# A fused attention and mixture-of-experts kernel: the passage from the last batch into the loop over tiles, in another order

## The chip, the cores and the metric

The kernel runs on one core of one Trainium2 chip. The metric is device time in microseconds of one launch, as the median of three runs. A core has five engines that run their own instruction streams and meet by semaphores: PE (matrix products), DVE (VectorE), ACT (ScalarE), POOL (GpSimd) and SP (which here only starts transfers and waits). The profile has one execution of the program; its times below are counted from the start of its span.

## The reference

The input is x and ctx of shape (4, 512, 256). First comes an attention by correlation, then a mixture of four experts of which each token takes two:

```
x = x + xattn(layernorm(x), ctx)         # per batch: corr of Q and K by FFT, top 6 lags, softmax,
                                         # V rolled by the lags and summed, times wo
xf = layernorm(x)                        # 2048 rows of 256
logits = xf @ wr + br;  top 2 of 4 -> softmax -> gates
h = gelu(xf @ w1[e] + b1[e]);  y[e] = h @ w2[e] + b2[e]          # H = 1024
c[e] = gelu(b1[e]) @ w2[e] + b2[e]
x = x + sum over the 2 chosen e of gate * (y[e] - c[e] + sum of all c)
```

## The kernel before, in words

The first phase goes batch by batch (B = 4 batches of 512 rows). For each batch `b` PE does the transforms and projections, DVE picks the lags, `add_att` adds the attention to x, `stats_x1` takes mean and variance of the result, POOL's `rsqrt` makes 1/sigma of them (four small operations), ACT's `norm_x1` writes the normalized rows into a ring of two buffers (`rows_ring`), and PE transposes them (`transpose_xhat`) and forms the router's `logits`. DVE's `choose` finds the two experts of each row, PE counts ahead (`prefix`), and DVE's `route` computes each row's place in a table in HBM that is sorted by expert (`rows_by_expert`). POOL then writes the rows there with eight indirect transfers per batch, `scatter`: four for the rows' first choice, four for the second.

The second phase goes over tiles of 256 rows of one expert: `transpose_tile` (PE), `split_x` (ACT, then DVE: the tile as a rounded part `xhat_hi` and a rest `xhat_lo`), `up` (PE, 48 products with `w1hi` and `w1lo`), `gelus` (ACT, in four pairs, each followed by a rounded copy `hidden_hi`), `split_h` (DVE, four `hidden_lo`), `down` (PE, 48 products), `shift_y` (DVE, `y_shifted`), `add_rows` (POOL: `y_gated`, then an indirect transfer that adds the rows to the output). The weights of the next tile's expert are split ahead by `split_w1` on ACT (`w1hi`) and DVE (`w1lo`). PE's order in a tile is: transposes of tile t+1, `up(t)`, `down(t-1)`.

The first five tiles (EARLY = 5) are full with rows of batches 0 and 1 alone; their table is `first_table`. The others need the counts of all four batches, a second table (`second_table_counts`, `second_table_rows`; semaphore `s_table` reaches 2), the scatters of all batches (`s_scat`), and blank rows behind the last row of each expert, so that a tile that is not full reads padding: SP's four writes from `blank_row` at L353 and L354 (semaphore `s_fill`), whose places are in `fillrow`. Tile 5 is the first that waits for all of it (`load_tile` on SP, L323 to L328).

The order within each engine is written out by hand. Batch 3 (`b == B - 1`) is interleaved with tiles 0 to 3, written out, and from tile 4 on a hardware loop over pairs of tiles runs on every engine (`in_pairs`), in front of which each engine waits for `s_table` 2. Tile 15 and three half tiles of 128 rows behind it are written out again. An engine's instructions start in its own order: what stands behind a wait waits too.

## Time and profile before

| | before |
|---|---|
| median of 3 runs | 389.29 us (388.44 to 390.14) |
| the profiled execution's own time | 387.92 us |
| its span | 386.1 us |
| PE busy | 348.7 us (90%) |
| DVE busy | 250.2 us (65%) |
| ACT busy | 218.4 us (57%) |
| POOL busy | 167.7 us (43%) |
| mean granted TensorE clock | 0.965 |
| chain that ended last | PE 67%, DVE 10%, POOL 7%, issue 7%, DMA 3%, ACT 2% |

Busy is the time in which the engine executed something. The page also cuts the span in 40 slices of 9.65 us. A timeline lists the instructions of one engine in order; where the engine was idle before one, the idle time and what ended it stand in brackets. The chain that ended last is followed back from the last instruction, at each step to what released it.

### The profile page before, as it was taken

How to read it: one execution, taken by the hardware profiler on the slowest of the kernel's cores; microseconds unless marked ns; L12 is line 12 of the kernel's file. 1: busy time of each engine (PE TensorE's matmuls, PEld its weight loads, DVE VectorE, ACT ScalarE, POOL GpSimd, SP SyncE). 2: the span in 40 equal slices, each digit the busy share in tenths (PEclk: the TensorE clock that was granted, in tenths of full speed). 3: DMA queues.
4: the chain of work that ended last, by engine and by line, in shares of the span. 5: the costliest groups of instructions: out<-in, count | busy, mean ns of one | idle time of the engine just before them, and what ended most of it. 6: DMA issues, size and time to landing. Idle time of an engine off the chain costs nothing.

```text
span 386.1 us, 8194 instructions
## 1 busy us (share of the span) xinstructions
PE 348.7 (90%) x2463; PEld 325.4 (84%) x2464; DVE 250.2 (65%) x657; ACT 218.4 (57%) x438; POOL 167.7 (43%) x216
## 2 busy tenths in 40 slices
PE   8899999999979969999159999999999999999770
PEld 8788698689667769999159999999999999999660
DVE  5557689597978957983715656666566665677640
ACT  1533647536236489676227866668766687656330
POOL 3470712827672380387320455333553335544431
PEclk9999999999999998999759999999999999999896
DMA  8962345346244720223450332123321232211200
GB/s 274 389 218 57 95 188 163 111 164 197 78 151 114 222 98 24 58 85 42 127 112 2 55 55 41 19 49 52 55 43 16 46 41 41 37 20 22 26 7 0
DMA packets 25819, 34.69 MB, mean 90 GB/s; under 512 B 2976, under 2 KB 22336, under 8 KB 25792
## 3 DMA queue, kind: packets, MB, share of 16 engines
q0 software_dynamic: 7664, 12.67, 16.3%
q1 hardware_dynamic: 13776, 17.48, 14.4%
q10 hardware_dynamic: 4352, 4.20, 3.7%
q8 instruction: 14, 0.23, 0.3%
q14 instruction: 13, 0.11, 0.1%
HBM read 22.17 MB, written 12.56 MB: 90 GB/s over the span
## 4 chain that ended last, share of the span: by engine, by line
PE 67%; DVE 10%; POOL 7%; issue 7%; DMA 3%; ACT 2%; SPq 1%; DVEq 1%; ACTq 0%; POOLq 0%
PE banks L1402 7%; PE banks L1401 7%; PE banks L1403 7%; PE banks L1211 7%; PE banks L1383 6%; PE banks L1384 6%; PE banks L1385 6%; PE banks L1186 3%; POOL rows_by_expert L416 3%; PE banks L1234 3%; PE banks L1251 2%; PE banks L1380 2%; PE banks L1381 2%; PE banks L1359 2%; PE banks L1224 1%
## 5 line engine op out<-in xcount | busy, mean ns | idle before, releaser
L1401 PE MATMUL banks<-w2hi,hidden_hi 128*128 x280 | 78.7, 281 | 1.1 <-DVE hidden_lo L992 1.1
L1402 PE MATMUL banks<-w2lo,hidden_hi 128*128 x280 | 79.1, 283 | 0.0
L1403 PE MATMUL banks<-w2hi,hidden_lo 128*128 x280 | 79.1, 282 | 0.0
L992 DVE TENSOR_TENSOR hidden_lo<-hidden,hidden_hi 128x512 fp32r<-128x512 f32 (+1 forms) x76 | 48.4, 654 | 43.0 <-ACT hidden_hi L613 42.9
L1383 PE MATMUL banks<-xhat_hi,w1hi 128*128 128x256 f32 x256 | 75.3, 294 | 0.9 <-DVE xhat_lo L973 0.9
L457 POOL TENSOR_TENSOR y_gated<-y_shifted,gates_tile 128x256 f32<-128x256 f32 x35 | 31.5, 900 | 99.1 <-DVE y_shifted L1014 95.5
L1384 PE MATMUL banks<-xhat_lo,w1hi 128*128 128x256 f32 x256 | 73.7, 288 | 0.0
L1385 PE MATMUL banks<-xhat_hi,w1lo 128*128 128x256 f32 x256 | 73.7, 288 | 0.0
L466 POOL DMA_INDIRECT out<-y_gated,tokens_tile x35 | 56.7, 1621 | 16.0 <-issue 16.0
L626 ACT ACTIVATE hidden<-banks,b_tile 128x256 f32<-128x256 f32 x128 | 53.5, 469 | 13.6 <-PE banks L1385 13.6
L1401 PEld LDWEIGHTS banks<-w2hi,hidden_hi 128*128 128x128 f32 x280 | 53.2, 190 | 1.4 <-issue 1.4
L1403 PEld LDWEIGHTS banks<-w2hi,hidden_lo 128*128 128x128 f32 x280 | 52.6, 188 | 0.0
L1402 PEld LDWEIGHTS banks<-w2lo,hidden_hi 128*128 128x128 f32 x280 | 52.4, 187 | 0.0
L416 POOL DMA_INDIRECT rows_by_expert<-rows_ring,positions x32 | 34.4, 1075 | 40.3 <-DVE rows_ring L876 30.5
L1383 PEld LDWEIGHTS banks<-xhat_hi,w1hi 128*128 128x128 f32 x256 | 50.7, 198 | 1.1 <-DVE xhat_lo L973 1.1
L1384 PEld LDWEIGHTS banks<-xhat_lo,w1hi 128*128 128x128 f32 x256 | 50.6, 198 | 0.0
L1385 PEld LDWEIGHTS banks<-xhat_hi,w1lo 128*128 128x128 f32 x256 | 50.4, 197 | 0.0
L1005 DVE TENSOR_TENSOR w1lo<-w1raw,w1hi 128x1024 fp32r<-128x1024 f32 x38 | 45.3, 1233 | 4.9 <-issue 4.4
L613 ACT ACTIVATE hidden_hi<-hidden 128x512 fp32r<-128x512 f32 (+1 forms) x76 | 45.5, 598 | 3.5
L594 ACT ACTIVATE w1hi<-w1raw 128x1024 fp32r x38 | 38.2, 1053 | 12.4 <-issue 10.1
L603 ACT ACTIVATE xhat_hi<-banks 128x512 fp32r<-128x512 f32 (+1 forms) x19 | 10.7, 562 | 42.6 <-PE banks L1359 42.6
L1014 DVE TENSOR_TENSOR y_shifted<-banks,row_shift 128x256 f32<-128x256 f32 x35 | 14.5, 421 | 13.9 <-PE banks L1403 11.7
(218 smaller groups left out, 649.1 us busy)
## 6 DMA issues: line engine op xcount, KB each, us to landing
rows_in<-rows_by_expert SPq DMA_DIRECT2D x16, 261.0 KB, 3.6
w1raw<-in_L_ffn_w POOLq DMA_DIRECT2D x4, 1024.0 KB, 6.2
w_stage<-in_L_ffn_w ACTq DMA_DIRECT2D x16, 256.0 KB, 2.8
x_ring<-in_x SPq DMA_DIRECT2D x4, 512.0 KB, 5.8
ctx_ring<-in_ctx SPq DMA_DIRECT2D x4, 512.0 KB, 4.5
residual_ring<-in_x SPq DMA_DIRECT2D x4, 512.0 KB, 7.6
out<-residual_ring SPq DMA_DIRECT2D x4, 512.0 KB, 2.8
rows_by_expert<-blank_row SPq DMA_DIRECT2D x6, 261.0 KB, 3.8
```

The source lines that it names most:

```text
L416: pool.indirect_dma_start(out=rows[:, :], out_offset=bass.IndirectOffsetOnAxis(ap=pos[:, b, k, i:i + 1], axis=0), in_=pay[:, r, i, :], in_ ...
L466: pool.indirect_dma_start(out=out_rows, out_offset=bass.IndirectOffsetOnAxis(ap=idt[:, r, s, :], axis=0), in_=yg[:, r, s, :], in_offset=No ...
L613: nc_act(hhi[:, r, two, 0:n], hs[:, two, 0:n], ACT.Copy).then_inc(s_hhi, 1)
L626: nc_act(dst, src, ACT.Gelu, bias=b1c[:, r, h:h + 1]).then_inc(s_gelu, 1)
L992: v.tensor_tensor(hlo[:, r, two, 0:n], hs[:, two, 0:n], hhi[:, r, two, 0:n].bitcast(F32), ALU.subtract).then_inc(s_hlo, 1)
L1005: v.tensor_tensor(w1lo[:, r, c, :], w1raw[:, bass.ds(e, 1), c, :].rearrange("p a h -> p (a h)"), w1hi[:, r, c, :].bitcast(F32), ALU.subtra ...
L1383: mm(dst, w1hi[:, r, c, w], xhi[:, r, c, :], start=(c == 0), stop=False)
L1384: mm(dst, w1hi[:, r, c, w], xlo[:, r, c, :], start=False, stop=False)
L1385: last = mm(dst, w1lo[:, r, c, w], xhi[:, r, c, :], start=False, stop=(c == DC - 1))
L1401: mm(dst, hh, whi, start=(h == 0), stop=False)
L1402: mm(dst, hh, wlo, start=False, stop=False)
L1403: last = mm(dst, hl, whi, start=False, stop=(h == HC - 1))
```

## The change

Six things are moved; the arithmetic is the same.

- POOL: in batches 2 and 3 `rsqrt(b)` now stands ahead of the scatters of batch b-1, which are no longer cut in two. Of batch 3's own scatters the first four stay ahead of tile 0's `add_rows` and the second four move behind it.
- DVE, batch 3: w1 of tile 0, `add_att(3)`, `stats_x1(3)`, the input of tile 0 and `row_shift_first` now stand ahead of `route(2)`. `row_shift` stands ahead of `choose(3)`, and `split_h` of tile 0 is one piece behind it.
- ACT: `norm_x1(3)` directly after tile 0's `split_x`; the copy of batch 3's transposed rows and tile 1's `split_x` ahead of all of tile 0's gelus. PE: `transpose_xhat(3)` ahead of tile 1's transposes.
- `fillrow` is computed in `route(3)` with a semaphore of its own, and SP's padding writes wait for it instead of the second table and stand ahead of tile 4's load.
- DVE: `split_w1` of tiles 3 and 4 ahead of the two parts of the second table.
- Tile 4 is taken out of the loop. PE does `up(4)`, then tile 5's transposes, then `down(3)`, and waits for the second table only behind them; ACT does tile 4's gelus in two halves with tile 5's `split_w1` and `split_x` between. The loop starts at tile 5.

Order of DVE in batch 3, from the `choose` of batch 2 on; `w2lo` is the split of w2, `rank` to `rows_ring` is `route(2)`, `residual_ring` is `add_att(3)`. Before:

```order
L1005 TENSOR_TENSOR w1lo<-w1raw,w1hi 128x1024
...
L767 TENSOR_TENSOR w2lo<-w_stage,w2hi 128x512 [waits w2_hi_ready]
L859 TENSOR_TENSOR rank<-banks,constants 128x16 [waits prefix_ready]
...
L876 TENSOR_TENSOR rows_ring<-gate_split 128x4x4 [waits vector_step]
L820 TENSOR_TENSOR residual_ring<-banks,residual_ring 128x1024 [waits residual_in1,att_ready]
L767 TENSOR_TENSOR w2lo<-w_stage,w2hi 128x512 [waits w2_hi_ready]
L1023 COPY rows_meta<-rows_in 128x10 [waits tile_in0]
L973 TENSOR_TENSOR xhat_lo<-banks,xhat_hi 128x512 [waits xhat_hi_ready]
L1055 TENSOR_TENSOR gelu_b_w_143<-banks,row_shift 128x512 [waits b2_in,c_ready]
L767 TENSOR_TENSOR w2lo<-w_stage,w2hi 128x512 [waits w2_hi_ready]
```

and now:

```order
L766 TENSOR_TENSOR w2lo<-w_stage,w2hi 128x512 [waits w2_hi_ready]
...
L1004 TENSOR_TENSOR w1lo<-w1raw,w1hi 128x1024
...
L819 TENSOR_TENSOR residual_ring<-banks,residual_ring 128x1024 [waits residual_in1,att_ready]
L731 BN_STATS stats_61<-residual_ring 128x6 [waits x1_rstd,x1_ready]
L734 BN_AGGR mean_var_62<-stats_61 128x2 [waits vector_step]
L1022 COPY rows_meta<-rows_in 128x10 [waits tile_in0]
L972 TENSOR_TENSOR xhat_lo<-banks,xhat_hi 128x512 [waits xhat_hi_ready]
L1054 TENSOR_TENSOR gelu_b_w_143<-banks,row_shift 128x512 [waits b2_in,c_ready]
L858 TENSOR_TENSOR rank<-banks,constants 128x16 [waits prefix_ready]
```

The statistics (`stats`, `mean_var`), which stood behind all of these before, now follow the addition directly, and `route(2)` begins only behind `row_shift_first` (`gelu_b_w`).

Order of SP's queue at the loop's entry; `tile_in` loads are `rows_in`, padding writes are `rows_by_expert<-blank_row`. Before:

```order
L328 DMA rows_in<-rows_by_expert 128x2x261
...
L328 ISA [waits meta_taken,tile_transposed]
L328 DMA rows_in<-rows_by_expert 128x2x261
L353 TENSOR_LOAD fill_row [waits table_ready]
...
L354 DMA rows_by_expert<-blank_row 128x2x261
...
L354 DMA rows_by_expert<-blank_row 128x2x261
L269 UNCONDITIONAL_BRANCH [waits scattered1,scattered0,padding_written]
```

and now:

```order
L329 DMA rows_in<-rows_by_expert 128x2x261
L353 TENSOR_LOAD fill_row [waits fill_row_ready]
...
L354 DMA rows_by_expert<-blank_row 128x2x261
...
L354 DMA rows_by_expert<-blank_row 128x2x261
L324 TENSOR_LOAD tile_table
...
L329 ISA [waits meta_taken,tile_transposed]
L329 DMA rows_in<-rows_by_expert 128x2x261
L270 UNCONDITIONAL_BRANCH [waits scattered0,scattered1,padding_written,table_ready]
```

The four padding writes (first and last shown) have gone ahead of the fifth tile load, behind a wait for `fill_row_ready`; the wait for `table_ready` has moved to the loop's start.

Order of ACT for tile 4; `hidden` is a gelu, `hidden_hi` its rounding, `w1hi` and `xhat_hi` belong to tile 5. Before, in the loop, a tile's pairs stand in a row and the next tile's `w1hi` behind them:

```order
L603 ACTIVATE xhat_hi<-banks 128x512 [waits hidden_sums,tile_transposed]
L626 ACTIVATE hidden<-banks,b_tile 128x256 [waits hidden_sums]
L613 ACTIVATE hidden_hi<-hidden 128x512 [waits gelu_ready,expert_out]
L626 ACTIVATE hidden<-banks,b_tile 128x256 [waits hidden_sums]
L613 ACTIVATE hidden_hi<-hidden 128x512 [waits gelu_ready]
L626 ACTIVATE hidden<-banks,b_tile 128x256 [waits hidden_sums]
L613 ACTIVATE hidden_hi<-hidden 128x512 [waits gelu_ready]
L594 ACTIVATE w1hi<-w1raw 128x1024
```

and now, for tile 4:

```order
L623 ACTIVATE hidden<-banks,b_tile 128x256 [waits hidden_lo_ready,hidden_sums,b1_tile_ready,table_ready]
L610 ACTIVATE hidden_hi<-hidden 128x512 [waits gelu_ready,expert_out]
L623 ACTIVATE hidden<-banks,b_tile 128x256 [waits hidden_sums,hidden_lo_ready] x2
L610 ACTIVATE hidden_hi<-hidden 128x512 [waits gelu_ready]
L591 ACTIVATE w1hi<-w1raw 128x1024
L591 ACTIVATE w1hi<-w1raw 128x1024
L600 ACTIVATE xhat_hi<-banks 128x512 [waits hidden_sums,tile_transposed]
L623 ACTIVATE hidden<-banks,b_tile 128x256 [waits hidden_sums,hidden_lo_ready,b1_tile_ready]
L610 ACTIVATE hidden_hi<-hidden 128x512 [waits gelu_ready]
```

`w1hi` and `xhat_hi` of tile 5 now stand between the second and the third pair.

The diff:

```diff
--- before.py
+++ after.py
@@ -240,6 +240,7 @@
         s_xtl, s_xtlc, s_cka = sem("last_xhat_transposed"), sem("last_xhat_t_copied"), sem("first_c_read")
         s_blank, s_fill, s_x1out = sem("blank_ready"), sem("padding_written"), sem("x1_written")
         s_zero = sem("zeros_ready")
+        s_fillrow = sem("fill_row_ready")
         s_dve, s_pool = sem("vector_step"), sem("gpsimd_step")
         s_gam, s_gamhi, s_gamlo, s_ck, s_kb = [sem(n) for n in
             ("gelu_b1_ready", "gelu_b1_hi_ready", "gelu_b1_lo_ready", "c_ready", "row_shift_ready")]
@@ -347,11 +348,12 @@
             x1_out(B - 1)
             load_tile(2, 0, 1)
             load_tile(3, 1, 1)
-            load_tile(4, 0, 2)
-            sp.wait_ge(s_table, 2)
+            sp.wait_ge(s_fillrow, 1)
             for e in range(E):
                 r = sp.value_load(fillrow[0:1, e:e + 1], min_val=e * REGION, max_val=e * REGION + N)
                 sp.dma_start(rows[bass.ds(r, TS), :].rearrange("(s p) c -> p s c", p=P), blank[:, :, :].broadcast_to((P, NS, ROW))).then_inc(s_fill, 16)
+            load_tile(4, 0, 2)
+            sp.wait_ge(s_table, 2)
             sp.wait_ge(s_fill, 16 * (SPARE + E))
             for r in range(2):
                 sp.wait_ge(s_scat[r], 16 * 2 * NI * (B // 2))
@@ -438,12 +440,8 @@
                     if b + 2 != 2:
                         fold_ctx(b + 2)
                     load_w1(b + 2)
-                if b >= B - 2:
-                    scatter(b - 1, (0,))
                 rsqrt(b, mv2, vare2, rstd2, nmr2, s_mv2, s_rstd2, s_xhat)
-                if b == B - 2:
-                    scatter(b - 1, (1,))
-                elif 0 < b < B - 2:
+                if b:
                     scatter(b - 1)
 
 
@@ -471,12 +469,11 @@
             def tile(t, r, turn):
                 add_rows(t, r)
 
-            scatter(B - 2, (1,))
-            scatter(B - 1)
-
+            scatter(B - 1, (0,))
             pool.wait_ge(s_scat[0], 16 * 2 * NI * (B // 2))
             pool.wait_ge(s_x1out, 16 * B)
             add_rows(0, 0, True)
+            scatter(B - 1, (1,))
             pool.wait_ge(s_scat[1], 16 * 2 * NI * (B // 2))
             in_pairs(pool, tile, 1, ND - 1)
             for t in range(ND, NT):
@@ -691,16 +688,14 @@
 
             act.wait_ge(s_fx, B)
             split_x(0, 0, True)
+            norm_x1(B - 1)
             split_w2(4 * E - 1)
             split_w1(1, 1, True)
+            copy_xhat(B - 1)
+            split_x(1, 1, True)
             act.wait_ge(s_x1, B)
             act.wait_ge(s_w2, 4 * E)
-            gelus(0, 0, True, range(0, 4))
-            norm_x1(B - 1)
-            split_x(1, 1, True)
-            gelus(0, 0, True, range(4, HC - 2))
-            copy_xhat(B - 1)
-            gelus(0, 0, True, range(HC - 2, HC))
+            gelus(0, 0, True)
             split_w1(2, 0)
             split_x(2, 0)
             exp_gap(B - 1)
@@ -710,7 +705,11 @@
             gelus(2, 0)
             tile(3, 1, 1)
             act.wait_ge(s_table, 2)
-            in_pairs(act, tile, 4, ND - 2)
+            gelus(4, 0, False, range(0, HC // 2))
+            split_w1(5, 1)
+            split_x(5, 1)
+            gelus(4, 0, False, range(HC // 2, HC))
+            in_pairs(act, tile, 5, ND - 2)
             for t in range(ND - 1, NT):
                 tile(t, t % 2, t // 2, "last" if t == NT - 1 else None)
 
@@ -859,6 +858,8 @@
                 v.tensor_tensor(rank[:, :, :], ps[:, log_bank(b), 64:64 + NI * E].rearrange("p (i e) -> p i e", e=E),
                                 const("REGION").rearrange("p (i e) -> p i e", e=E), ALU.add).then_inc(s_rank, 1)
                 dve.wait_ge(s_rank, b + 1)
+                if b == B - 1:
+                    v.tensor_tensor(fillrow[:, :], counts[:, :], const("REGION", 1)[:, 0:E], ALU.add).then_inc(s_fillrow, 1)
                 for k in range(2):
                     last = v.tensor_tensor(pick[:, k, :, :], onehot[:, k, :, :], rank[:, :, :], ALU.mult)
                 step(last)
@@ -916,8 +917,6 @@
                 v.memset(taken[:, E:E + 1], 0.0).then_inc(s_table, 1)
 
             def second_table_counts():
-
-                step(v.tensor_tensor(fillrow[:, :], counts[:, :], const("REGION", 1)[:, 0:E], ALU.add))
 
                 step(v.tensor_scalar(scri[:, 0, :], counts[:, :], float(P - 1), None, ALU.add))
                 step(shift(scri[:, 1, :], scri[:, 0, :], P.bit_length() - 1))
@@ -1097,39 +1096,37 @@
                     choose(b - 1)
                 if b == 0:
                     fold_ctx_early(2)
-                if b == B - 1:
-                    split_w1(0, 0)
                 split_w2(4 * b + 1)
                 if b + 2 < B:
                     fold_x(b + 2)
                 if b == 0:
                     dve.wait_ge(s_gamhi, 1)
                     v.tensor_tensor(gamlo[:, :], gam[:, :], gamhi[:, :].bitcast(F32), ALU.subtract).then_inc(s_gamlo, 1)
+                if b == B - 1:
+                    split_w1(0, 0)
+                    add_att(b)
+                    stats_x1(b)
+                    take_in(0, 0, 0, True)
+                    split_x(0, 0)
+                    row_shift_first()
                 if b:
                     route(b - 1)
+                split_w2(4 * b + 2)
                 if b < B - 1:
-                    split_w2(4 * b + 2)
-                add_att(b)
+                    add_att(b)
                 if b < B - 1:
                     top_lags(b + 1)
                     split_w2(4 * b + 3)
 
 
-            split_w2(4 * E - 2)
-            take_in(0, 0, 0, True)
-            split_x(0, 0)
-            row_shift_first()
             split_w2(4 * E - 1)
-            stats_x1(B - 1)
             split_w1(1, 1)
-            split_h(0, 0, True, range(0, KF // 2))
             take_in(1, 1, 0, True)
             split_x(1, 1)
-            split_h(0, 0, True, range(KF // 2, KF - 1))
+            row_shift()
             choose(B - 1)
-            split_h(0, 0, True, range(KF - 1, KF))
+            split_h(0, 0, True)
             pass_meta(0, 0, True)
-            row_shift()
             take_in(2, 0, 1)
             split_x(2, 0)
             split_w1(2, 0)
@@ -1143,20 +1140,21 @@
             pass_meta(1, 1, True)
             take_in(3, 1, 1)
             split_x(3, 1)
+            split_w1(3, 1)
             second_table_counts()
             split_h(2, 0)
-            split_w1(3, 1)
             shift_y(1)
             pass_meta(2, 0)
             take_in(4, 0, 2)
             split_x(4, 0)
+            split_w1(4, 0)
             second_table_rows()
             split_h(3, 1)
-            split_w1(4, 0)
             shift_y(2)
             pass_meta(3, 1)
             dve.wait_ge(s_table, 2)
-            in_pairs(dve, tile, 4, ND - 2)
+            tile(4, 0, 2)
+            in_pairs(dve, tile, 5, ND - 2)
             for t in range(ND - 1, NT):
                 tile(t, t % 2, t // 2, "last" if t == NT - 1 else None)
             shift_y(NT - 1)
@@ -1415,8 +1413,8 @@
             transpose_tile(0, 0, 0, True)
             unmoved(3, range(0, HC // 2))
             up(0, 0, True)
+            transpose_xhat(B - 1)
             transpose_tile(1, 1, 0)
-            transpose_xhat(B - 1)
             unmoved(3, range(HC // 2, HC))
             logits(B - 1)
             transpose_tile(2, 0, 1)
@@ -1425,8 +1423,11 @@
             down(0, 0, True)
             tile(2, 0, 1)
             tile(3, 1, 1)
+            up(4, 0)
+            transpose_tile(5, 1, 2)
+            down(3, 1)
             pe.wait_ge(s_table, 2)
-            in_pairs(pe, tile, 4, ND - 2)
+            in_pairs(pe, tile, 5, ND - 2)
             for t in range(ND - 1, NT):
                 tile(t, t % 2, t // 2, "last" if t == NT - 1 else None)
             down(NT - 1, (NT - 1) % 2)
```

## Rows read from the trace of the kernel before

In windows the columns are: length of the window, then busy us (and instructions) of PE, PEld, DVE, ACT and POOL, the granted clock, the share of the DMA engines, GB/s.

**Rows 1.** The page, part 2: PE busy and its granted clock in 40 slices.

```profile
PE   8899999999979969999159999999999999999770
...
PEclk9999999999999998999759999999999999999896
```

**Rows 2.** Timeline of PE, 112 to 198: start us, length us, what, [idle before].

```profile
114.66 1.09 PE L1272 MATMUL banks<-constants,rows_ring 128*128 128x128 f32 x8 [2.84 <-ACT rows_ring L494]
...
129.78 0.60 PE L1359 MATMUL banks<-constants,rows_in 128*128 128x128 f32 x4
...
132.63 0.39 PE L1383 MATMUL banks<-xhat_hi,w1hi 128*128 128x256 f32 x1 [0.87 <-DVE xhat_lo L973]
...
142.06 1.09 PE L1272 MATMUL banks<-constants,rows_ring 128*128 128x128 f32 x8 [2.96 <-ACT rows_ring L494]
...
154.43 0.29 PE L1291 MATMUL banks<-chosen,constants 128*128 128x16 f32 x2
...
197.29 1.11 PE L1359 MATMUL banks<-constants,rows_in 128*128 128x128 f32 x4 [12.37 <-DMA rows_in<-rows_by_expert]
```

**Rows 3.** Windows of the core; PEclk is the granted clock.

```profile
147.00:151.00 4.00, 4.00 (x24) 4.00 (x22) 3.69 (x26) 3.95 (x7) 0.00 (x0) 0.57 0.00 0
```

**Rows 4.** Chain of waits, 190 to 224: start us, length us, what.

```profile
194.10 3.06 DMA rows_in<-rows_by_expert
...
211.40 0.44 PE banks L1359 x4
...
223.34 0.44 PE banks L1359 x4
```

**Rows 5.** Timeline of DVE, 107 to 209, columns as in rows 2.

```profile
107.89 0.38 DVE L735 BATCH_NORM_AGGREGATE mean_var<-stats 128x2 f32<-128x6 f32 x4
...
148.76 0.75 DVE L848 TENSOR_TENSOR chosen_so_far<-chosen_so_far,chosen 128x4 f32<-128x4 f32 x4
...
153.47 0.69 DVE L1069 TENSOR_TENSOR row_shift<-row_shift,c_sum 128x512 f32<-128x512 f32 x1
...
158.84 0.17 DVE L876 TENSOR_TENSOR rows_ring<-gate_split 128x16 f32<-128x16 f32 x1
...
179.71 0.19 DVE L1032 COPY tokens_tile<-rows_meta 128x2 int32<-128x2 int32 x1 [4.01 <-DMA out<-y_gated,tokens_tile]
...
185.22 0.15 DVE L963 TENSOR_TENSOR tile_table<-table_f,scratch_row 1x3 int32<-1x3 f32 x1
...
205.77 0.69 DVE L992 TENSOR_TENSOR hidden_lo<-hidden,hidden_hi 128x512 fp32r<-128x512 f32 x1 [0.74 <-ACT hidden_hi L613]
...
208.15 1.23 DVE L1005 TENSOR_TENSOR w1lo<-w1raw,w1hi 128x1024 fp32r<-128x1024 f32 x1 [0.24 <-issue]
```

**Rows 6.** Timeline of POOL, 110 to 177.

```profile
110.46 0.24 POOL L379 TENSOR_SCALAR var_eps<-mean_var 128x4 f32<-128x4 f32 x1
...
113.00 1.16 POOL L416 DMA_INDIRECT rows_by_expert<-rows_ring,positions  x1 [0.56 <-issue]
...
159.82 1.25 POOL L416 DMA_INDIRECT rows_by_expert<-rows_ring,positions  x1 [14.39 <-DVE rows_ring L876]
...
163.94 0.97 POOL L416 DMA_INDIRECT rows_by_expert<-rows_ring,positions  x1 [0.30 <-issue]
...
169.34 1.50 POOL L416 DMA_INDIRECT rows_by_expert<-rows_ring,positions  x1 [0.30 <-issue]
...
175.99 1.61 POOL L466 DMA_INDIRECT out<-y_gated,tokens_tile  x1 [0.48 <-issue]
```

**Rows 7.** Timeline of the SP queue, 117 to 200.

```profile
123.61 1.57 SPq L328 DMA_DIRECT2D rows_in<-rows_by_expert  x2
...
186.59 3.83 SPq L354 DMA_DIRECT2D rows_by_expert<-blank_row  x4
```

**Rows 8.** Line L416, only the scatter that starts at 117.2.

```profile
DMA to landing us min/median/max: 5.3/5.3/5.3
```

**Rows 9.** The page, part 5: busy us, mean ns of one, after the bar.

```profile
L594 ACT ACTIVATE w1hi<-w1raw 128x1024 fp32r x38 | 38.2, 1053 | 12.4 <-issue 10.1
```

## The prediction

> **What bounds the kernel now.** I read the page first. In part 2 PE is busy in nine tenths or more of most slices, and one hole stands out: slices 20 and 21 (183 to 203 us) show 1 and 5, with the granted clock at 7 and 5 [rows 1]. PE sets the end, so every hole in it on the way into the loop is time, and nothing else is. The timeline of PE then gives the holes from batch 3 on and what ended each: 2.84 us for batch 2's normalized rows, 0.87 us for `xhat_lo` of tile 0, 2.96 us for batch 3's normalized rows, and 12.37 us for tile 5's rows [rows 2]. After two of them the clock is low: 0.57 in 147 to 151 [rows 3], and the tile that begins at 197.29 takes 14.1 us until 211.40 where the next takes 11.9 (211.40 to 223.34) [rows 2, 4]. From there on PE is full, so work after the loop's entry shifts as a block.
>
> The hole of 12.4 us has a readable chain. Batch 3's routing ends at 159.0 [rows 5]; eight scatters follow on POOL from 159.82, the last issued at 169.34; then tile 0's second gated half is issued at 175.99 [rows 6]. DVE waits 4.01 us until it has landed, at 179.71, and only then writes the second table, ready at 185.4 [rows 5]. SP, which waits for that table, issues four padding writes from 186.59 [rows 7], waits for them, and tile 5's load lands 3.06 us after 194.10 [rows 4].
>
> **The change part by part.** All shifts are at PE; minus is earlier.
>
> *Batch 2's statistics (POOL).* They are ready at 107.89 + 0.38 = 108.3 [rows 5], yet the four POOL operations start at 110.46, behind four scatters [rows 6]; PE starts 4.2 us after them, at 114.66 [rows 2]. Run first, they start at 108.3 or 108.4 and PE at 112.5: -2.1 (between -2.8, the whole hole, and 0). DVE's and ACT's work behind the same norm comes with it.
>
> *Batch 1's scatters, moved behind.* They now start when the statistics are done: 2.5 us lie between 110.46 and the next scatter at 113.00, so at 110.9; eight in a row span 9.5 us from first to last (159.82 to 169.34), so the last is issued at 120.4 where it was at 117.19 [rows 6]. That last one took 5.3 us to land [rows 8], 122.5, and SP issued tile 0's load at 123.61 [rows 7]. The add of 175.99 landed 3.7 us later, at 179.71 [rows 5, 6]; with 3.7 to 5.3 us the load goes out at 125.1 to 126.8 and, on the 3.06 us of a load [rows 4], lands at 128.3 to 129.9. PE wants it at 129.78 - 2.1 = 127.7 [rows 2]. I take +0.8 (0 to +3.1, where both latencies are at their worst).
>
> *Around tile 0 (DVE).* Batch 3's w2 split no longer stands before `xhat_lo` of tile 0, so the 0.87 us hole goes: -0.8 (0 to -0.9). Routing of batch 2 now comes after `row_shift_first`, and PE's third block of tile 0 waits for its `rank`: +0.3 (0 to +1).
>
> *Batch 3's statistics first.* They now precede routing, the last w2 splits and the input of tile 0, and on POOL no scatter stands ahead of them. They are ready before tile 0's transposes (128.5); with the 4.2 us from there to normalized rows that batch 2 took, and 2 us more if POOL is disturbed, the rows are there at 134.7 at the latest, and PE comes for them after tile 0's first product, 132.63 - 2.0 + 5.8 = 136.4. The 2.96 us hole goes [rows 2]: -3.0. What comes late next is ACT: all eight gelus of tile 0 stand behind the transposed copy now, but PE's next product consumes them pair by pair at about the pace at which they come, so I charge nothing (0 to +3 if ACT is late). With PE dense there the low clock of 147 to 151 should not come: 4 x 0.43 = -1.7 (0 if it falls anyway) [rows 3]. Together PE is about 6.5 us early by tile 1's end.
>
> `row_shift` now stands before `choose` of batch 3. Before, `choose` ended at 149.5 and PE took it at 154.43, 4.9 us later; `row_shift` took the time from there to 154.2, but for one `hidden_lo` of 0.7: 3.9 us [rows 2, 5]. One microsecond of margin stays; counted as 0 (0 to +5). Routing of batch 3 follows on DVE, and three more `hidden_lo` of 0.65 stand ahead of it now: it ends 6.5 - 1.9 = 4.6 us earlier.
>
> *Padding, scatter halves, second table.* `fill_row` is written inside batch 3's routing, so the four padding writes (3.83 us of issue [rows 7]) go out some 25 us before they were, behind tile 3's load and ahead of tile 4's. That load is what queues behind the new wait on SP: routing's end 154.4, less 1.3 for `fill_row` near its start, plus 1.2 and 3.83 and 1.2 puts its issue at 159.3 and its landing at 162.4; PE wants it a whole product and a half before 178.4, near 166. The first gating waits for four scatters of batch 3 instead of eight; the fourth was issued 5.4 us before the eighth [rows 6]. So the add is issued at 175.99 - 5.4 - 4.6 = 166.0, has landed at 169.7, and DVE, which came to that wait at 179.71 - 4.01 = 175.7 and now comes at 171.1, passes it. From there to the table it had 5.7 us of work [rows 5]; `w1lo` of tile 4, 0.24 + 2 x 1.23, now stands ahead: 179.5, or up to 2 less, as DVE waited for the late gating a second time before; I take 179.0. The last scatters end with POOL's whole block, 4.6 us earlier than the 177.6 of before, and land at 175 to 177. Tile 5's load goes out 1.2 us after the table, as the padding did (185.4 to 186.59 [rows 5, 7]), and lands at 183.3. PE reached its hole at 197.29 - 12.37 = 184.9; it is now there at 178.4 and has tile 4's first product ahead of tile 5's transposes (5.8 us, half of what an 11.9 us tile leaves beside them [rows 4]), so it wants tile 5 at 184.2. The 12.4 us go in full, with the 14.1 - 11.9 = 2.2 us of slow clock behind them: -14.6 (tile 5 may be 5 us late, -9.6).
>
> *What is late next.* In the loop DVE finishes the next tile's `w1lo` at 208.15 + 2 x 1.23 = 210.6, only 0.8 us before PE takes that tile at 211.40 [rows 4, 5]. For tile 4 the gelus are cut in halves: the first cannot start before the table and the first `hidden_lo` of tile 3, 179.7. A pair with its rounding comes every 0.69 + 0.74 = 1.43 us [rows 5]; two pairs end at 182.6. Then stand `w1hi` of tile 5, 2 x 1.05 us [rows 9] and some 0.4 of issue, and its `xhat_hi`, a copy of half that width, 0.6: 185.7. The last two pairs end at 188.5, `hidden_lo` at 189.2, `w1lo` at 191.9; PE is through tile 3's second product and two sets of transposes at 184.2 + 5.8 + 0.7 = 190.7. New wait: +1.2 (0 to +3). ACT and DVE have slack in each later tile (0.74 us before a `hidden_lo`), so it is paid once.
>
> Sum: -2.1 + 0.8 - 0.8 + 0.3 - 3.0 - 1.7 - 14.6 + 1.2 = -19.9. Against the profiled execution's own 387.92 us (span 386.1) that is 368.0. The median of the runs, 389.29, stands 1.4 above it, so I give 369.4 as the time to be measured.
>
> The second half of batch 3's scatters is where POOL and DVE share work. The rows show scatters of 0.97 us (163.94), but 1.25 and 1.50 us at 159.82 and 169.34, the last beside a `w1lo` of DVE [rows 6]. [...] This is rival A.
>
> **The rivals.**
> A. Tile 5, or tile 0, is still late. The four moved scatters lie beside `hidden_lo` and `w1lo` of DVE; four times a `w1lo` of 1.23 us [rows 5] puts their landing at 180 to 182, after the table, and tile 5's load up to 3 us later than planned, 2 of them felt; with tile 0 at its late end (2.3 more): 369.4 + 4.3 = 373.7. For it: 5.3 us was seen [rows 8]. Against: 2 to 4 us of slack before the table.
> B. DVE is late for batch 3: `row_shift` pushes `choose`, PE waits before its second product of tile 0, and routing and table slip with it. Up to 5 us, with a fall of the clock as after the 2.96 us hole (1.7): 376.1. For it: 1 us of margin. Against: no other operation is moved ahead of `choose` there.
> C. The latencies at their good end, no wait before tile 5's product and the whole 2.84 us hole gone: 0.8 + 0.3 + 1.2 + 0.7 = 3.0 less, 366.4.
> D. Slower. DVE enters the loop late and stays late: a wait before the first product recurs in each of the 11 whole tiles from tile 5 on. The gain without that wait is 21.1 us, so at 1.9 us a tile it is eaten; at 2.5 us it ends at 369.4 - 1.2 + 27.5 = 395.7. For it: a margin of only 0.8 us a tile. Against: the 0.74 us of idle time before each of four `hidden_lo` in a tile [rows 5], which make up a late start within a tile or two.
> E. The padding only hid another wait, since tile 5's load also waits for both scatter semaphores. Half of the 14.6 us stays: 376.7. Against: 169.34 + 5.3 is 174.6, long before the load at 194.10 [rows 4, 6, 8].
>
> **How the numbers follow.** Forecast 0.60, A 0.19, B 0.08, C 0.07, D 0.02, E 0.04. 366 to 376 holds the forecast, A, C and most of B. Half a per cent, 1.9 us, is about what the runs can tell from no change. Faster by more: all but D and a trace of the rest, 0.96; within: 0.02; slower: 0.02.
>
> **What would show it.** Right: no PE idle over 2 us between 130 and the tail; PE's first matmul of the loop's second product near 192; padding writes issued near 153 to 158; granted clock 1.00 from 130 to 350; the tail as long as before. Wrong: a PE wait at tile 5's transposes over 1 us (A, E), one before tile 0's second product (B), or waits on `w1lo` in more than two tiles (D).

## The result, and the profile after

The changed kernel takes 370.22 us (median of 4, 369.69 to 370.61) against 389.08 us (388.44 to 390.14) for the kernel before, run beside it: a ratio of 0.951, 95% interval 0.949 to 0.954, faster by 18.9 us. The profiled execution took 369.89 us (span 367.9, granted clock 0.986). The forecast was 369.4 us.

The engines are busy for about as long as before in a shorter span: PE 344.8 us (94%), DVE 252.2 (69%), ACT 217.7 (59%), POOL 167.1 (45%). The chain that ended last is PE 68%, DVE 10%, issue 6%, DMA 5%, POOL 4%, ACT 4%.

The page's part 2 of the changed kernel (40 slices of 9.2 us) answers to [rows 1]:

```profile
PE   8899999999989999999989999999999999999660
PEclk9999999999999999999999999999999999999896
```

The two slices with 1 and 5 are gone, and the clock falls nowhere before the tail. The timeline of PE in the changed kernel (start us, length us, what, [idle before and what ended it]) answers to [rows 2]:

```profile
102.36 0.40 PE L1289 MATMUL banks<-chosen,constants 128*128 128x16 f32 x2 [1.05 <-DVE chosen_so_far L847]
...
113.77 1.03 PE L1270 MATMUL banks<-constants,rows_ring 128*128 128x128 f32 x8
...
128.56 0.60 PE L1357 MATMUL banks<-constants,rows_in 128*128 128x128 f32 x4
...
133.00 0.39 PE L1381 MATMUL banks<-xhat_hi,w1hi 128*128 128x256 f32 x1 [0.67 <-DVE rank L858]
...
148.04 0.29 PE L1289 MATMUL banks<-chosen,constants 128*128 128x16 f32 x2
...
185.30 0.66 PE L1357 MATMUL banks<-constants,rows_in 128*128 128x128 f32 x4 [1.02 <-DMA rows_in<-rows_by_expert]
186.20 0.38 PE L1399 MATMUL banks<-w2hi,hidden_hi 128*128 x1 [0.24 <-issue]
...
193.44 0.38 PE L1381 MATMUL banks<-xhat_hi,w1hi 128*128 128x256 f32 x1 [0.78 <-DVE w1lo L1004]
```

Of the holes of 2.84, 0.87, 2.96 and 12.37 us none is left; three short waits (0.67, 1.02, 0.78) have come in their place. A fourth, of 1.05 us at 102.36, lies ahead of the changed code; run 5 takes it up. Batch 3's `prefix` stands at 148.04 where it was at 154.43 [rows 2]. Tile 5's first product stands at 193.44; in the timeline of PE in the kernel before it was at 211.59:

```profile
211.59 0.36 PE L1383 MATMUL banks<-xhat_hi,w1hi 128*128 128x256 f32 x1
```

That is 18.15 us earlier, which is the whole gain of the span (386.1 - 367.9 = 18.2).

### The profile page after: what moved, and what is told of

It is laid out like the page before. It is cut to its first block, busy times and chain, and to the rows that moved or that the text cites. A ratio compares the mean times of both kernels' runs of the same rounds, so it can differ in the third digit from the quotient of the medians.

```text
span 367.9 us, 8183 instructions
## 1 busy us (share of the span) xinstructions
PE 344.8 (94%) x2463; PEld 321.1 (87%) x2464; DVE 252.2 (69%) x657; ACT 217.7 (59%) x438; POOL 167.1 (45%) x216
## 4 chain that ended last, share of the span: by engine, by line
PE 68%; DVE 10%; issue 6%; DMA 5%; POOL 4%; ACT 4%; DVEq 1%; SPq 1%; ACTq 0%; POOLq 0%
PE banks L1209 8%; PE banks L1399 7%; PE banks L1400 7%; PE banks L1401 7%; PE banks L1381 7%; PE banks L1382 7%; PE banks L1383 7%; PE banks L1184 3%; PE banks L1232 3%; PE banks L1378 2%; PE banks L1379 2%; ACT hidden L623 2%; PE banks L1357 2%; DVE w1lo L1004 1%; POOL rows_by_expert L418 1%
## 5 line engine op out<-in xcount | busy, mean ns | idle before, releaser
L1381 PE MATMUL banks<-xhat_hi,w1hi 128*128 128x256 f32 x256 | 73.8, 288 | 1.5 <-DVE w1lo L1004 0.8
L1382 PE MATMUL banks<-xhat_lo,w1hi 128*128 128x256 f32 x256 | 72.4, 283 | 0.0
L1383 PE MATMUL banks<-xhat_hi,w1lo 128*128 128x256 f32 x256 | 72.4, 283 | 0.0
L455 POOL TENSOR_TENSOR y_gated<-y_shifted,gates_tile 128x256 f32<-128x256 f32 x35 | 32.4, 925 | 85.3 <-DVE y_shifted L1013 79.6
L1381 PEld LDWEIGHTS banks<-xhat_hi,w1hi 128*128 128x128 f32 x256 | 49.0, 191 | 2.2 <-issue 1.0
L1382 PEld LDWEIGHTS banks<-xhat_lo,w1hi 128*128 128x128 f32 x256 | 49.1, 192 | 0.0
L1383 PEld LDWEIGHTS banks<-xhat_hi,w1lo 128*128 128x128 f32 x256 | 49.0, 191 | 0.0
L499 ACT ACTIVATE spectra<-banks 128x512 f32<-128x512 f32 x16 | 9.6, 598 | 22.7 <-PE banks L1184 22.7
```

The source lines that it names most:

```text
L1381: mm(dst, w1hi[:, r, c, w], xhi[:, r, c, :], start=(c == 0), stop=False)
L1382: mm(dst, w1hi[:, r, c, w], xlo[:, r, c, :], start=False, stop=False)
L1383: last = mm(dst, w1lo[:, r, c, w], xhi[:, r, c, :], start=False, stop=(c == DC - 1))
```

## The experiments

Twelve runs. The kernel before was run beside each group of four: 390.28 us beside the first, 390.78 beside the second, 390.42 beside the third, so medians of different groups are compared by their ratios. "up(5)" is the start of tile 5's first product on PE, a mark ahead of the tail and its clock.

| run | median us | ratio, 95% interval | up(5) at |
|---|---|---|---|
| 5 changed kernel, again | 370.14 | 0.948 [0.944, 0.952] | 193.12 |
| 1 padding late | 380.17 | 0.974 [0.970, 0.978] | 202.99 |
| 2 scatters whole | 371.56 | 0.952 [0.949, 0.955] | 195.47 |
| 3 tile 4 in the loop's order | 377.54 | 0.967 [0.965, 0.970] | 200.88 |
| 4 batch 3's statistics late | 375.06 | 0.960 [0.955, 0.965] | 196.94 |
| 6 table split | 370.72 | 0.951 [0.947, 0.955] | 193.36 |
| 7 table split, bias early | 370.63 | 0.949 [0.945, 0.953] | 193.22 |
| 8 both roots late | 377.74 | 0.970 [0.965, 0.975] | 202.62 |
| 9 last entries first | 369.19 | 0.946 [0.943, 0.948] | 191.72 |
| 10 all three at the entry | 366.75 | 0.940 [0.937, 0.943] | 191.21 |
| 11 only the padding moved | 383.25 | 0.983 [0.980, 0.987] | 204.90 |
| 12 batch 2's root late | 370.78 | 0.950 [0.947, 0.953] | 194.43 |

### 1. The padding behind the second table again

```
+            load_tile(4, 0, 2)
+            sp.wait_ge(s_table, 2)
-            sp.wait_ge(s_fillrow, 1)
             for e in range(E): ...          # the four padding writes
-            load_tile(4, 0, 2)
-            sp.wait_ge(s_table, 2)
```

> The changed kernel with one part undone: SyncE issues tile 4's load first, then waits for the second table, then issues the four padding writes, waits for them and loads tile 5. Theory 1 (the padding was what kept tile 5 away, the scatters were not): the table is ready at 180.8 us as in the changed kernel, the writes are issued from 182.0 for 3.8, and tile 5 lands some 7 to 7.5 us later than at 186.3, so PE has a hole of 8 to 9 us before tile 5's transposes in place of 1.0, and the granted clock falls behind it for about 2 us more: 370.2 + 7.2 + 1 to 2 = 378 to 380 us. Theory 2 (rival E of the prediction: tile 5's load waits for the scatters as well, and the padding only hid that): the hole grows by less than half, and the time stays under 374. The rest of the time to the kernel before (389.1) then belongs to the other parts: about 9 to 10 us.

Measured: 380.17 us. Timeline of SP's queue in this run:

```profile
182.38 4.09 SPq L355 DMA_DIRECT2D rows_by_expert<-blank_row  x4
190.62 4.77 SPq L329 DMA_DIRECT2D rows_in<-rows_by_expert  x3
```

Its timeline of PE:

```profile
193.73 1.11 PE L1356 MATMUL banks<-constants,rows_in 128*128 128x128 f32 x4 [9.37 <-DMA rows_in<-rows_by_expert]
```

And its windows behind the hole (busy time of PE, PEld, DVE, ACT and POOL, then the granted clock, the DMA share and GB/s):

```profile
192.00:200.00 8.00, 6.27 (x31) 6.13 (x31) 4.32 (x7) 4.65 (x9) 0.00 (x0) 0.52 0.41 108
```

Tile 5's load goes out at 190.62, behind the four writes and their landing, and the hole is 9.37 us instead of 1.02, with the clock at half speed behind it. Theory 1 holds, with a time 0.2 us above its range; the padding alone was worth 9 to 10 us in the changed kernel (by the ratios, and by the medians), and rival E is out.

### 2. All eight scatters ahead of the first gated add

```
-            scatter(B - 1, (0,))
+            scatter(B - 1)
             ...                             # wait, add_rows(0, 0, True)
-            scatter(B - 1, (1,))
```

> The changed kernel with one part undone: all eight scatters of batch 3 stand before the gated add of tile 0, instead of four before and four behind it. Theory 1 (the add's landing feeds the table by way of VectorE): the add is issued some 5.4 us later than at 166.1 us, lands at 175 to 176, VectorE waits for it 3 to 4 us ahead of the second table, and both the first product of tile 4 and tile 5's load follow the table: 370.2 + 3 to 4 = 373 to 374.5 us, with 1 to 2 more if the clock falls. Theory 2 (the add's place does not matter, since VectorE reaches its wait late, at 172.2 us, and the second half now lands only at 175.8): within 1 us of 370.2. GpSimd's waiting time for the last scatters is shorter in either.

Measured: 371.56 us, within the interval of the changed kernel. The add is issued 5.1 us later (171.23 instead of 166.12), but DVE comes to its landing at 174.4 and waits 0.60 us only. up(5) is 2.4 us later than in the repeat; of that 0.4 us is a longer wait for `rank` (1.40 against 1.04 us), which stands ahead of the edit. Behind the edit PE waits 0.80 us for `y_shifted` at 174.23, a wait that the changed kernel doesn't have, and the table is ready 2 us later, after the 0.60 us of waiting and a `w1lo` of tile 4 that took 2.96 instead of 2.37 us. Theory 2 is nearer for the time: the place of the add was worth 0 to 2 us. The prediction had it 10 us earlier than in the kernel before; here it is 4.8 us earlier.

### 3. Tile 4 in the loop's order

```
-            up(4, 0)
-            transpose_tile(5, 1, 2)
-            down(3, 1)
             pe.wait_ge(s_table, 2)
+            tile(4, 0, 2)                   # and ACT: gelus(4) in one piece
```

> The changed kernel with one part undone: TensorE takes tile 4 in the loop's own order (tile 5's transposes and tile 3's second product before the first product of tile 4), and ScalarE's gelus of tile 4 are not cut in halves around the work for tile 5. Theory 1 (the new order is worth the time that tile 5's rows are still away): TensorE stands at 178.4 us with nothing but tile 5's transposes and waits for them until 186.3, so a hole of 6 to 7.5 us, less the 1.0 and 0.8 us of waits that the changed kernel has there, and a fall of the granted clock behind it: 370.2 + 5 to 7 = 375 to 377 us. Theory 2 (VectorE and ScalarE, 6.1 us of waiting in the hidden rows of tile 4, set this stretch whatever TensorE's order): within 2 us of 370.2.

Measured: 377.54 us. Timeline of PE in this run:

```profile
186.33 1.09 PE L1356 MATMUL banks<-constants,rows_in 128*128 128x128 f32 x4 [6.70 <-issue]
```

Its windows (the clock is the third number from the end):

```profile
186.00:192.00 6.00, 5.67 (x29) 5.70 (x30) 1.14 (x3) 2.07 (x4) 4.00 (x4) 0.56 0.64 119
```

The hole of 6.7 us and the slow clock are there: theory 1, with a time 0.5 us above its range. The profile puts this wait down to issue, but DVE's copy of the same tile's rows starts at 186.32, as their load lands. The reordering of tile 4, on PE and ACT together, was worth about 7 us; without it the early table and padding would still have left more than half of the old hole.

### 4. Batch 3's statistics late

On DVE, ACT and PE batch 3 stands as in the kernel before; DVE, cut:

```
                 if b:
                     route(b - 1)
-                split_w2(4 * b + 2)
                 if b < B - 1:
-                    add_att(b)
+                    split_w2(4 * b + 2)
+                add_att(b)
...
+            stats_x1(B - 1)                 # behind two w2 splits, tile 0's input, row_shift_first
```

> The changed kernel with one part undone: batch 3's attention add, its statistics, its normalization on ScalarE and its transposes on TensorE stand where they stood in the kernel before, on all three engines, and row_shift stands behind batch 3's choice again; scatters, padding and tile 4 stay as changed. Theory 1 (statistics first is worth the two holes of 0.87 and 2.96 us and the slow clock after them): those holes come back at about 130 and 140 us, the granted clock falls in the 5 us after, and everything after shifts by 4 to 6 us; tile 5's load shifts with it, so nothing is made up: 374.5 to 376.5 us. Theory 2 (a shift before tile 5 is made up at tile 5, whose rows are waited for 1 us anyway): the holes are there, but routing of batch 3 and the table do not move, and the time rises by 3 us at the most: under 373.5.

Measured: 375.06 us (371.95 to 376.52). Timeline of PE:

```profile
131.01 0.38 PE L1385 MATMUL banks<-xhat_hi,w1hi 128*128 128x256 f32 x1 [0.89 <-DVE xhat_lo L974]
...
140.90 1.33 PE L1274 MATMUL banks<-constants,rows_ring 128*128 128x128 f32 x8 [3.44 <-ACT rows_ring L491]
...
196.94 0.38 PE L1385 MATMUL banks<-xhat_hi,w1hi 128*128 128x256 f32 x1 [1.34 <-DVE w1lo L1006]
```

Both holes are back, and the clock is 0.70 from 142 to 147. `prefix` of batch 3 is 4.7 us later (152.74), up(5) only 3.5 us: PE no longer waits for tile 5's rows. So theory 1 for the price at batch 3 and theory 2 for 1.2 us of it: what is lost ahead of tile 5 is partly made up there. By the ratios the statistics' place was worth about 4 us (3.5 to 4.7). The profiled execution (371.95) is the fastest of the four, 3 us under their median: up(5) is 3.5 us late in it, but its tail is 1.3 us shorter than in the changed kernel's (22.5 against 23.8 us from the last long wait to the end).

### 5. The changed kernel once more

> The changed kernel itself, as the yardstick beside the next runs on one chip and for what differs from one execution to another. Both theories: 370 to 371.5 us. If the two new waits of TensorE ahead of the changed code (0.56 us at 77.4 us, 1.05 us at 102.4 us) are a matter of phase that the change has set once (theory 1), they stand here at the same places with the same sizes within 0.2 us; if they are noise of one execution (theory 2), at least one of them is missing.

Measured: 370.14 us (median of 6). Timeline of PE of this execution:

```profile
112.51 1.09 PE L1270 MATMUL banks<-constants,rows_ring 128*128 128x128 f32 x8 [0.73 <-ACT rows_ring L491]
...
123.34 1.98 PE L1258 MATMUL banks<-value_wo,mix_t 128*128 128x512 f32 x4 [0.50 <-ACT mix_t L558]
...
127.96 0.60 PE L1357 MATMUL banks<-constants,rows_in 128*128 128x128 f32 x4
```

The two waits ahead of the changed code (at 77.4 and 102.4 us) are missing here, as theory 2 has it. But they are no matter of one execution: the wait at 102 us stands in the profiles of all eleven other experiments (1.03 to 1.05 us, 1.48 in run 10), also in run 11, which is the kernel before with only the padding moved. Only this profile and that of the kernel before lack it. So two courses of this stretch exist, and which one an execution takes does not hang on the change alone, since here one kernel took both. Without the waits PE comes some 2 us earlier and waits at batch 2's rows instead, and up(5) differs by 0.3 us from the first execution. A delay of PE of 2 us ahead of batch 2 is thus almost free.

### 6 and 7. The table announced earlier, and the bias loaded earlier

```
-                                cut[:, 0:1].broadcast_to((1, ND - EARLY)), ALU.add)
+                                cut[:, 0:1].broadcast_to((1, ND - EARLY)), ALU.add).then_inc(s_table, 1)
+            def second_table_halves(): ...  # the last three entries, called behind pass_meta(3, 1);
+                                            # s_table 3, waited for behind the loop
```

> The changed kernel with one wait shortened: the second table is announced as soon as its entries for tiles 5 to 15 are written, some 3.5 us before its last three entries (half tiles behind the loop), which VectorE now computes after it has passed on tile 3's metadata; every engine waits for those only behind the loop. Theory 1 (the remaining waits at the loop's entry, 1.3 us for tile 5's rows and 0.8 us for w1lo of tile 5, both hang on the moment the table is done): the table is announced at about 177.4 us instead of 180.9, tile 5's rows land near 182.5, hidden_lo of tile 3 starts 3.5 us earlier and with it ScalarE's gelus of tile 4; both waits go: 2.0 us less than the changed kernel, about 368.3 us. Theory 2 (the rows wait goes, but VectorE with three entries to compute behind tile 3 is as late with tile 5's splits as before, so the wait for w1lo stays or grows): 0.5 to 1.3 us less.

```
             sp.wait_ge(s_corr, 2 * B)          # moved up with the two waits before it (cut)
+            sp.wait_ge(s_cwo, 2 * B)
+            sp.dma_start(kb[:, :, :], b2.partition_broadcast(P)).then_inc(s_b2, 16)
+            sp.wait_ge(s_table, 1)          # and the waits for the scatters
             load_tile(0, 0, 0, True)
```

> The split table and one more edit: SyncE issues the load of the second bias (which VectorE's row_shift_first takes) ahead of its waits for the first table and for the scatters, instead of behind the loads of tiles 0 and 1. Theory 1 (the wait of 0.67 us for rank of tile 0, seen as 0.67 to 1.79 us in the runs so far, is VectorE waiting for that load): VectorE no longer waits for it, the wait for rank goes to under 0.2 us, and the time falls by another 0.5 to 1 us against the split table alone: about 367.5 us. Theory 2 (VectorE would be late with rank anyway, since batch 2's routing stands behind row_shift_first): the wait stays at 0.5 us or more and the time is that of the split table within 0.3 us.

Measured: 370.72 and 370.63 us, no gain in either; run 6's theory 2 had still given 0.5 to 1.3 us. Timeline of DVE with the split table:

```profile
183.96 0.19 DVE L1035 COPY tokens_tile<-rows_meta 128x2 int32<-128x2 int32 x1 [3.33 <-DMA out<-y_gated,tokens_tile]
...
184.40 1.04 DVE L903 TENSOR_TENSOR scratch_row<-scratch_row 1x1 f32<-1x1 f32 x3
...
187.66 0.15 DVE L966 TENSOR_TENSOR tile_table<-table_f,scratch_row 1x3 int32<-1x3 f32 x1
...
190.86 2.36 DVE L1008 TENSOR_TENSOR w1lo<-w1raw,w1hi 128x1024 fp32r<-128x1024 f32 x2
```

And of PE:

```profile
193.36 0.38 PE L1387 MATMUL banks<-xhat_hi,w1hi 128*128 128x256 f32 x1 [2.66 <-DVE w1lo L1008]
```

The rows wait is gone (tile 5's load goes out at 177.72 instead of 182.00), but `w1lo` of tile 5 starts at 190.86, as in the changed kernel (190.93), so PE waits 2.66 us for it instead: theory 2. DVE stands idle for 3.33 us until a gated add has landed, and computes the three entries only then. With the bias early the wait for `rank` is gone, and DVE no longer waits for that load (theory 1's mechanism), yet `w1lo` is waited for 3.35 us and up(5) stands at 193.22: theory 1's gain did not come. In the changed kernel, its repeat and both of these up(5) lies within 193.12 to 193.44, and each time `w1lo` is what PE waits for. Two paths lead there. In the changed kernel it is ACT's gelus behind the table: DVE waits 1.89 us for `xhat_hi` and 0.29 us for `hidden_hi`. With the split table `xhat_hi` comes 1.8 us earlier (184.97 instead of 186.79), and it is the landing of the gated add and then the three entries: DVE is busy without a wait from 183.96 on. That the second path ends where the first did is not a rule; run 9 shortens it.

up(5) does not tell all here. Behind these longer waits the granted clock is 0.70 in run 6 (193.3 to 199.0) and 0.65 in run 7 (193.2 to 201.0), where the changed kernel and its repeat have 1.00, and the next tile's product starts at 206.80 and 207.56 instead of 205.40 and 205.08. Both profiled executions (372.55 and 373.36) lie 2 to 3 us above their medians, so most executions lost less.

### 8 and 12. The reciprocal roots behind four scatters

```
+                if b >= B - 2:              # run 12: b == B - 2
+                    scatter(b - 1, (0,))
                 rsqrt(b, mv2, vare2, rstd2, nmr2, s_mv2, s_rstd2, s_xhat)
+                if b >= B - 2:
+                    scatter(b - 1, (1,))
```

> The changed kernel with one part undone on GpSimd alone: in batches 2 and 3 the first half of the previous batch's scatters stands ahead of the reciprocal root again, the rest behind it. Theory 1 (the root's place is what closed batch 2's hole): the root of batch 2 starts some 3.5 to 4 us after its statistics, behind four scatters, and TensorE waits 2.5 to 3 us for batch 2's normalized rows at about 113 us, as in the kernel before; batch 3 has slack for it. The granted clock may fall after it. 370.2 + 2 to 3.5 = 372 to 374 us. Theory 2 (the hole closed because the statistics themselves stand earlier relative to TensorE, which is 2.1 us later at 105 us than it was): a hole of 1 us or less and a time within 1 us of the changed kernel.

Measured: 377.74 us. Timeline of POOL with both roots late:

```profile
135.35 0.97 POOL L418 DMA_INDIRECT rows_by_expert<-rows_ring,positions  x1 [16.55 <-DVE rows_ring L881]
...
140.22 0.23 POOL L381 TENSOR_SCALAR var_eps<-mean_var 128x4 f32<-128x4 f32 x1
```

And of PE:

```profile
144.40 1.97 PE L1274 MATMUL banks<-constants,rows_ring 128*128 128x128 f32 x8 [6.25 <-ACT rows_ring L495]
```

The time is 3.7 us over the upper end of theory 1's range, and not for batch 2 (its hole is 1.31 us): batch 3 has no slack. DVE's new order puts `route(2)` behind the statistics, so the scatters ahead of the root wait for `route(2)` until 135.35 and are through at 140.22, 9 us after the statistics (131.15). The two edits of batch 3 are one: the normalized rows are early only if both engines take their part first. With DVE's old order the hole at batch 3's rows is 2.96 us with POOL's old order (the kernel before) and 3.44 us with its new one (run 4); with DVE's new order it is 6.25 us with POOL's old order and none with its new one.

> The changed kernel with the first four scatters of batch 1 ahead of batch 2's reciprocal root again, batch 3 left as changed: the part of the GpSimd order that the prediction priced at 2.1 us. Theory 1 (of the 7.5 us that both batches cost together, batch 3's 6.25 us hole and its slow clock were nearly all, and batch 2's root is worth little at the end because a later wait takes up its delay): a hole of 1.3 to 2.5 us before batch 2's rows, the wait for rank at tile 0 smaller by as much, and 370.5 to 371.5 us. Theory 2 (it is worth what it was priced at): everything behind it is 2 us later and the time is 372 to 372.7 us.

Measured: 370.78 us, a hole of 1.29 us before batch 2's rows, no wait for `rank`, up(5) 1.0 to 1.3 us later than in the two executions of the changed kernel, and a ratio between theirs. Theory 1: batch 2's root was worth about 1 us at tile 5 and no more at the end (the ratios do not tell the two kernels apart), where 2.1 had been charged.

### 9 and 10. A version that beats both

Run 9 is run 6 with `second_table_halves()` ahead of `pass_meta(3, 1)`. Run 10 adds the early bias and, on DVE:

```
-            tile(4, 0, 2)
+            take_in(5, 1, 2)
+            split_x(5, 1)
+            split_h(4, 0, False, range(0, KF // 2))
+            split_w1(5, 1)
+            split_h(4, 0, False, range(KF // 2, KF))
+            shift_y(3)
+            pass_meta(4, 0)
```

> The split table with its last three entries computed ahead of tile 3's metadata instead of behind it. In the split table's run VectorE waited 3.33 us for the landing of tile 1's gated add at 180.6 us and only then computed the three entries, 3.7 us of small operations with TensorE waiting 2.66 us for w1lo of tile 5. Theory 1 (that order made the new wait): the entries fill the idle 3.3 us, w1lo of tile 5 comes some 2 to 3 us earlier, its wait falls to 0 to 1 us, the clock does not fall at 190 us, and the time is 1.5 to 2.5 us under the changed kernel, 368 to 369 us. Theory 2 (ScalarE's gelus of tile 4 and the hidden_lo behind them set w1lo whatever VectorE does before): the wait stays over 1.5 us and the time at 370 to 371 us.

> The kernel with three entries first, plus two edits: the second bias is loaded ahead of SyncE's waits for the first table and the scatters, and VectorE splits tile 5's w1 (w1lo) between the second and third hidden_lo of tile 4 instead of behind the fourth. Theory 1 (the waits for rank, for tile 5's rows and for w1lo are all that separates TensorE from being full between 114 us and the tail): none of the three is over 0.3 us, the product of tile 5 starts near 190 us instead of 193.3, and the time is 367 us, 3 us under the changed kernel. Theory 2 (each gain is met by the next engine that is late: hidden_lo of tile 4 for its second product, or ScalarE): a new wait of 1 us or more in tile 4's second product or tile 6's entry, and under 1.5 us gained.

Measured: 369.19 and 366.75 us. In run 9 the wait for `w1lo` falls to 0.86 us and up(5) comes at 191.72: theory 1 for the wait. Its time did not quite come: the median is 1 us under the changed kernel's, not 1.5 to 2.5, and the interval (0.943 to 0.948) meets that of the repeat (0.944 to 0.952). Timeline of DVE in run 10:

```profile
188.71 2.35 DVE L1008 TENSOR_TENSOR w1lo<-w1raw,w1hi 128x1024 fp32r<-128x1024 f32 x2
```

And of PE:

```profile
184.50 0.60 PE L1369 MATMUL banks<-constants,rows_in 128*128 128x128 f32 x4
...
190.70 0.61 PE L1369 MATMUL banks<-constants,rows_in 128*128 128x128 f32 x4
191.21 0.38 PE L1393 MATMUL banks<-xhat_hi,w1hi 128*128 128x256 f32 x1
```

No wait over 0.2 us stands on PE between 103 us and the loop: theory 1 again. The ratio to the kernel before is 0.940 [0.937, 0.943], against 0.948 [0.944, 0.952] and 0.951 [0.949, 0.954] for the changed kernel: about 3 us, and the fastest version here. It has two edits more than run 9, and no run separates them. up(5) comes at 191.21, not near 190: PE has no wait left there, and 1.48 us of it went at 102.03, ahead of the changed code.

### 11. The kernel before with the padding alone moved

```
+                if b == B - 1:              # in route
+                    v.tensor_tensor(fillrow[:, :], counts[:, :], ...).then_inc(s_fillrow, 1)
...
-            load_tile(4, 0, 2)
-            sp.wait_ge(s_table, 2)
+            sp.wait_ge(s_fillrow, 1)
             ...                             # the four padding writes
+            load_tile(4, 0, 2)
+            sp.wait_ge(s_table, 2)
```

> The kernel before with the padding alone moved: fill_row computed in batch 3's routing, the four padding writes issued behind tile 3's load, everything else as it was. Theory 1 (the padding is its own 7 to 8 us of the hole, whatever else is done): the second table is ready at 185.4 us as before, tile 5's load goes out at 186.6 and lands near 189.7 instead of 197.2, so the hole of 12.4 us shrinks to 4.8: 7 to 8 us under the kernel before, or 382.5 to 383.5 us; the slow clock behind the hole stays, or gives up to 1 us back. Theory 2 (rival E: tile 5's load waits for scatters that land late): the hole stays over 8 us and under 4.5 us is gained.

Measured: 383.25 us, 7.2 us under the kernel before. Timeline of PE:

```profile
190.03 1.11 PE L1361 MATMUL banks<-constants,rows_in 128*128 128x128 f32 x4 [4.54 <-DMA rows_in<-rows_by_expert]
```

Hole and time are theory 1's. The transposes of tile 5 start 7.3 us earlier than in the kernel before (190.03 against 197.29), which is the padding; the hole shrinks by 7.8 us because PE also comes to it 0.6 us later. The 4.5 us that are left are table and order.

The single prices do not add up to the gain: padding 9 to 10, tile 4's order 7, the statistics 4 are already more than 18.9 us, since what one edit leaves open, another can no longer use. The place of `split_w1` of tiles 3 and 4 ahead of the table and that of `row_shift` ahead of `choose` were not run by themselves.

## Why the prediction was right, and where its steps missed

**The hole at tile 5 and its clock (-14.6).** The step that carried the sum held but for the time of the table. PE's `up(4)` starts at 178.36 (178.4 was worked out), the padding goes out at 153.68 (153 to 158), the add at 166.12 (166.0), and the clock stays at 1.00. But the second table was ready at 180.9, not at 179.0. DVE came to the add's landing at 172.2, not at 171.1, and `w1lo` of tile 3 on the way there took 2.76 us beside POOL instead of 2 x 1.23; behind it three small table operations took 1.32 us beside `y_gated` where run 10 has 0.51; and half a microsecond had been taken off the 179.5 that the sum gave. Tile 5's load went out at 182.00 and PE waited 1.02 us, with 0.65 us more until it ran at its pace (7.36 us from tile 5's transposes to the end of the next ones, 6.71 without a wait in run 10). The term should have been about -13. It is the one that was mis-sized: up(5) was worked out for 191.9 and came at 193.44.

**What is late next (+1.2).** `w1lo` of tile 5 was waited for 0.78 us. The mechanism was the one named, gelus behind the table and `w1lo` last. What the term doesn't say is that DVE's own work is as late: runs 6 and 7 shorten the gelus' path, and up(5) stays at 193.2 to 193.4. Part of the rows wait cost nothing at the end.

**Batch 2's statistics (-2.1).** They were done at 108.8 and POOL's root started at 108.92. The repeat has PE at 112.51, where 112.5 was predicted; in the first execution PE came only at 113.77, delayed by the waits of 0.56 and 1.05 us ahead of it, and found the rows there. The 2.84 us hole also hung on that: with POOL's old order, but PE as late, it is 1.15 us in run 11. At tile 5 the root's place was worth about 1 us (run 12), since tile 0 waits for `rank` anyway. The step priced a local shift and took it for a shift of the end.

**Tile 0's load (+0.8).** It was issued at 125.50, within the 125.1 to 126.8 worked out, and landed before PE came at 128.56. In the repeat PE came at 127.96 and did not wait either. The charge was wrong by all of it. Together the two steps gave -1.3 at tile 0's transposes, and -1.2 was measured. That is luck: PE was late there by the two waits ahead of the changed code, and in the repeat, without them, it is -1.8.

**Around tile 0 (-0.8, +0.3).** The wait for `xhat_lo` is gone. That for `rank` is 0.67 us here and up to 1.79 us in other runs, not 0.3, and its cause was not named: DVE's `row_shift_first` waits for the bias load, which SP issues behind two tile loads. The timeline of DVE in the changed kernel:

```profile
132.17 0.69 DVE L1054 TENSOR_TENSOR gelu_b_w<-banks,row_shift 128x512 f32<-128x512 f32 x1 [1.59 <-DMA row_shift<-in_L_ffn_b]
```

And that of SP's queue:

```profile
125.50 1.58 SPq L329 DMA_DIRECT2D rows_in<-rows_by_expert  x2
127.12 0.47 SPq L347 DMA_DIRECT2D row_shift<-in_L_ffn_b  x1
```

The prediction looked at what stood ahead of `route(2)` on DVE, but not at what `row_shift_first` itself waits for.

**Batch 3 (-3.0, -1.7, and 1 us of margin at `choose`).** All three held: no hole, no slow clock, `choose` done at 146.8 and taken at 148.04. By `prefix` PE was 6.4 us early (6.5 predicted). Run 4 gives 4.7 us for it at that place and 3.5 at tile 5; run 8 shows that it hangs on POOL's order as much.

**The scatter halves.** They had been priced inside the tile 5 term, as if the add's place were needed in full; run 2 gives 0 to 2 us.

**From the profiled time to the median.** The sum gave 368.0 for the execution's own time and it was 369.89, so the sum was 1.9 us short. Nearly all of it lies ahead of up(5): behind that mark both executions take the same 174.5 us to the end of the span. The 1.4 us put on top was only 0.3 here, which took back 1.1 of it; that part of the small distance between 369.4 and 370.2 is luck.

Rival A named the right place with the wrong cause. The wait of 1.02 us at tile 5's transposes is just over the 1 us that had been named as its sign, but it is not the moved scatters that held the load. Timelines of POOL, DVE and SP's queue in the changed kernel:

```profile
175.77 0.61 POOL L455 TENSOR_TENSOR y_gated<-y_shifted,gates_tile 128x256 f32<-128x256 f32 x1 [2.04 <-DMA rows_by_expert<-rows_ring,positions]
180.79 0.15 DVE L962 TENSOR_TENSOR tile_table<-table_f,scratch_row 1x3 int32<-1x3 f32 x1
182.00 13.24 SPq L329 DMA_DIRECT2D rows_in<-rows_by_expert  x4
```

The last scatter had landed at 175.77, within the 175 to 177 of the forecast, 5 us before the table was done; the load went out 1.1 us behind the table. B, D and E did not come: `choose` was in time, no wait recurs in the loop, and run 1 settles E.

## What to carry to other kernels

A wait that comes last hides a chain on another engine: before a hole is priced as closed, work out when that engine is through with the next thing PE takes from it, and count its own waits for landings. Where work is moved to the front of one engine's order, follow it through every engine that hands it on; batch 3's root behind scatters on POOL cost 7 us (run 8 against run 12) once DVE's order had changed, while with DVE's old order POOL's alone closed nothing (run 4). And idle time ahead of a wait is the place for independent small work: with the same three table entries in front of `pass_meta` instead of behind it tile 5's product started 1.6 us earlier (run 9 against run 6).
